# Products with a square of zeros in four of five attention steps of a fused layer kernel

## The chip, the cores and the metric

The kernel runs on one core of a Trainium2 chip. The metric is the device time of one execution, in microseconds. The core has five engines with instruction streams of their own, which wait for each other by semaphores: PE (TensorE, matrix products, which write to eight banks of PSUM), DVE (VectorE), ACT (ScalarE), POOL (GpSimd) and SP (SyncE, which only issues transfers here).

## The reference, cut to what matters

```python
x = L0_attn_x                                   # (8, 512, 256)
# attention: 16 heads of 16, causal
q, k, v = heads(layernorm(x) @ W_qkv + b_qkv)
scores = einsum('bhqd,bhkd->bhqk', q, k) * 16 ** -0.5
attn = softmax(where(causal, -inf, scores))
x = x + einsum('bhqk,bhkd->bhqd', attn, v) @ W_out + b_out
# experts: each token takes the best 2 of 8
xn = layernorm(layernorm(x)) * gamma + beta     # the inner one also feeds the residual
cw = weights_of_top_2(softmax(xn @ gate_w))
out = sum_e cw[e] * (gelu(xn @ w1[e] + b1[e]) @ w2[e] + b2[e])
return x + layernorm(x) + out
```

## The kernel before

It has three stages. First, for each of the 8 batches, the input is normalised, turned and projected to queries, keys and values. Then comes the attention, in 32 units (`UNITS`) of four heads of a batch, u = 0 to 31. Then the experts, tile by tile of gathered tokens. Side work of the attention stage (output projection, norms, gate, splitting of the experts' weights in two halves of 16 bits) is spread between its units.

The order of the work in the attention is written by hand: `at(tick, stage, n)` puts every piece of work on a clock of ticks, 48 a unit, and each engine goes through the sorted list and does its part of each piece. An engine never leaves its order: an instruction that waits holds up all behind it.

In a unit there are five steps, `combo(u, i)` with i from 0 to 4. Each makes on PE, in this order:

- `scores_T` (line 641): transposed scores of unit u for one pair of heads, into a bank of 4, 5 and 6 in turn. ACT takes the exponential of them (lines 897 and 900);
- `maxima_ready`: a wait until DVE has taken the maxima from the pair of banks (0 and 1, or 2 and 3) that the next products overwrite (semaphore `maxed`), and at a unit's start until its queries and keys have come (`qk_in`);
- `maxima_scores` twice (line 613): scores of the unit that comes 11 steps later. DVE reduces them to row maxima (lines 1227 to 1233), which are needed before the exponentials of that unit;
- `scores_T` again, for the other pair (line 641);
- `maxima_masks` (line 626): the causal mask is added to the maxima's banks by a product with the identity. Only then may DVE begin on them.

The products of `scores_T` and `maxima_scores` use the upper or the lower half of the array's 128 rows (their heads' features, 48 or 50 rows of a half), and each step takes the halves in the order lower, upper, lower, upper or the reverse, so that neighbours lie in different halves. Those of line 626 use all rows.

Between the steps stands `weigh(u - 1, kt)` (line 685), four times a unit: exponentials times values in f32, four products of 32 columns of the array, accumulated in bank 7 (`O_BANK`), from `start` at kt = 0 to `stop` at kt = 2. The first waits until ACT has copied out what the unit before left in the bank (`copy_o`, line 912, semaphore `o_copied`). In ticks of a unit: steps at 2, 11, 20, 30, 39; weigh at 6, 16, 24, 34; `copy_o(u - 1)` at 41. Side work on PE: `out_proj` (line 697), `turn_x` (705), `gate` (713), `count` (723), and `top_turn` (661), the turning of the next unit's maxima.

```python
def combo(u, i):
    if i == 0:
        w.wait_ge(sem("top_in"), 16 * PAIR * (u + 1))
    ...
    scores_T(u, 2 * i, number)
    if later < UNITS:
        maxima_ready(later, slot)
        maxima_scores(later, slot, 1)
        maxima_scores(later, slot, 0)
    scores_T(u, 2 * i + 1, number + 1)
```

Of the kernel before, what the change touches and what calls it, by code (L numbers as in the profile page):

```python
# [10 lines left out]
F16 = mybir.dt.float16  # L11
# [3 lines left out]
P = 128  # L15
# [46 lines left out]
def build(nc, t):  # L62
    B, T, D = t["L0_attn_x"].shape
    E, _, F = t["L0_ffn_w1"].shape
# [5 lines left out]
    TT = T // P  # L70
# [3 lines left out]
    NG = H // HG  # L74
# [41 lines left out]
    with ctx:  # L116
        sems = {}

        def sem(name):
            if name not in sems:  # L120
                sems[name] = ctx.enter_context(nc.semaphore(name))
            return sems[name]
# [16 lines left out]
        arena = ctx.enter_context(nc.sbuf_tensor("arena", [P, WORDS], F32))  # L139
        banks = ctx.enter_context(nc.psum_tensor("banks", [P, 8, 512], F32))  # L140


        keep = Area(arena, 0, 3088)
        ident = keep.take(P)
        ident_h = keep.take(P // 2, F16)
        mask_b = keep.take(P // 2, BF16)
        upper_b = keep.take(P // 2, BF16)
        ones_b = keep.take(P // 2, BF16)
        prefer = keep.take(E)
        gamma = keep.take(D)  # L150
        beta = keep.take(D)
# [298 lines left out]
        TURNS, O_BANK = (4, 5, 6), 7  # L450
# [30 lines left out]
        def turn_bank(number):  # L481
            return banks[:, bank_of[number], :]

        def turn_free(number):

            return sem(uses[before_use[number]][2]), uses[before_use[number]][3]
# [24 lines left out]
        def v_and_ones(u, kt, h):  # L511

            return v_blocks[u % 2][:, kt, h:V_WIDE:HG]
# [35 lines left out]
        def tensor(pe):  # L549
            w = Once(pe)  # L550
# [49 lines left out]
            def maxima_ready(u, slot):  # L600
                w.wait_ge(sem(f"qk_in{u % 4}"), 128 * (u // 4 + 1))
                r = max_use(u, slot)
                if r >= 2:
                    w.wait_ge(sem("maxed"), r - 1)

            def maxima_scores(u, slot, j):

                half = slice(HALF_ROWS * j, HALF_ROWS * j + STACK)
                bank = max_banks(u, slot)[:, j, :]
                blocks = (((0, 1, 0), (1, 1, 2 * P)) if slot == 4 else ((slot // 2, 3, 0),) if slot % 2 == 0 else  # L610
                          ((slot // 2, 2, 0), (slot // 2, 0, 3 * P)))
                for h, qt, to in blocks:
                    pe.matmul(bank[:, to:to + (qt + 1) * P], q_st[u % 4][half, h, qt * P:qt * P + P],  # L613
                              k_st[u % 4][half, h, 0:(qt + 1) * P], start=(to == 0), stop=False, skip_group_check=True)

            def maxima_masks(u, slot):
                for j in range(PAIR):
                    bank = max_banks(u, slot)[:, j, :]
                    if slot == 4:
                        masked = bank.rearrange("p (h k) -> p h k", h=2)[:, :, P:2 * P]  # L620
                    elif slot % 2 == 0:
                        masked = bank[:, 3 * P:T]
                    else:
                        masked = bank[:, 2 * P:T].rearrange("p (h k) -> p h k", h=2)
                    mask = mask_b if len(masked.shape) == 2 else mask_b.unsqueeze(1).broadcast_to([P, 2, P])
                    m = pe.matmul(masked, ident_h, mask, start=False, stop=True, skip_group_check=True)  # L626
                m.then_inc(sem("scored"), 1)
# [7 lines left out]
            def scores_T(u, i, number):  # L635
                j, blocks = E_USES[i]
                half = slice(HALF_ROWS * j, HALF_ROWS * j + STACK + TOPS)
                if before_use[number] is not None:
                    w.wait_ge(*turn_free(number))
                for h, kt, to in blocks:  # L640
                    m = pe.matmul(turn_bank(number)[:, to:to + T - kt * P], k_st[u % 4][half, h, kt * P:kt * P + P],  # L641
                                  q_st[u % 4][half, h, kt * P:T], start=True, stop=True)
                m.then_inc(sem("scored_T"), 1)

            def combo(u, i):

                if i == 0:
                    w.wait_ge(sem("top_in"), 16 * PAIR * (u + 1))
                number = first_use[("combo", (u, i))]
                later, slot = divmod(M_SLOTS * u + i + AHEAD, M_SLOTS)  # L650
                scores_T(u, 2 * i, number)
                if later < UNITS:
                    maxima_ready(later, slot)
                    maxima_scores(later, slot, 1)
# [3 lines that stand above are left out]
                    maxima_masks(later, slot)  # L658
# [15 lines left out]
            def weigh(u, kt):  # L674
                w.wait_ge(sem("masked"), 3 * u + (3 if kt == 2 else 2))
                if kt == W_ORDER[0]:
                    w.wait_ge(sem("ones_set"), 1)
                    w.wait_ge(sem(f"v_in{u % 2}"), 16 * (u // 2 + 1))
                    if u > 0:
                        w.wait_ge(sem("o_copied"), u)  # L680
                    else:
                        w.wait_ge(sem("first_top_copied"), 1)
                for h in range(HG):
                    a, width = PT_AT[kt], T - kt * P
                    m = pe.matmul(banks[32 * h:32 * h + 32, O_BANK, kt * P:T], v_and_ones(u, kt, h),  # L685
                                  p_T[u % 2][:, h, a:a + width], start=(kt == W_ORDER[0]), stop=(kt == W_ORDER[-1]),
                                  tile_position=(0, 32 * h))
                m.then_inc(sem("weighed"), 1)

            def out_proj(b, half):  # L690
# [111 lines left out]
            for stage, n in timetable:  # L802
                if stage == "combo":
                    combo(*n)
                elif stage == "top_turn":
                    top_turn(n)
                elif stage == "weigh":
                    weigh(*n)
                elif stage == "out_proj":
                    out_proj(*n)  # L810
                elif stage == "turn_x":
                    turn_x(*n)
                elif stage == "gate":
                    gate(n)
                elif stage == "count":
                    count(n)
                elif stage == "turn":
                    turn_tokens(n)
                elif stage == "hidden":
                    hidden(*n)  # L820
                elif stage == "expert_out":
                    expert_out(*n)
# [770 lines left out]
        def gpsimd(g):  # L1593
            w = Once(g)
            own = Steps(sem("pool_steps"))
            own.mark(g.memset(ident, 0.0))
            own.mark(g.memset(ident_h, 0.0))
            own.mark(g.memset(mask_b, 0.0))
            own.mark(g.memset(ones_b, 1.0))
            m = own.mark(g.memset(upper_b, 1.0))  # L1600
            w.wait_ge(own.sem, m)
            g.affine_select(out=ident, in_=ident, compare_op=ALU.not_equal, fill=1.0, base=0, pattern=[[-1, P]],
# [343 lines left out]

        block = ctx.enter_context(nc.Block())
        block.tensor(tensor)
        block.scalar(scalar)
        block.vector(vector)  # L1950
        block.gpsimd(gpsimd)
        block.sync(sync)

# [22 lines left out]
```

## Time and profile before

| | us |
|---|---|
| median of 3 runs | 992.68 (991.67 to 997.17) |
| span of the profiled execution | 991.0 |
| first to last `copy_o` (line 912) | 142.8 to 548.5 |
| PE busy | 872.7 |
| DVE busy | 722.9 |
| ACT busy | 587.6 |
| POOL busy | 461.7 |
| granted TensorE clock, mean | 0.901 |

The runs' times are of whole executions, the span is from the first to the last instruction of the profiled one; the profile gives no other time for that execution, and its span lies 1.7 us under the median. A profile shows each engine's busy time, what ended each of its idle times, and the clock that TensorE was granted, as a share of full speed. That clock has two levels, 1.00 (2.4 GHz) and 0.50 (1.2 GHz); a value between them is a mean over a stretch with both. Matmuls overlap, and the time shown for one holds its way through the array: the distance between the starts of neighbours tells what each takes of the engine.

### The profile page before, as it was taken

How to read it: one execution, taken by the hardware profiler on the slowest of the kernel's cores; microseconds unless marked ns; L12 is line 12 of the kernel's file. 1: busy time of each engine (PE TensorE's matmuls, PEld its weight loads, DVE VectorE, ACT ScalarE, POOL GpSimd, SP SyncE). 2: the span in 40 equal slices, each digit the busy share in tenths (PEclk: the TensorE clock that was granted, in tenths of full speed). 3: DMA queues.
4: the chain of work that ended last, by engine and by line, in shares of the span. 5: the costliest groups of instructions: out<-in, count | busy, mean ns of one | idle time of the engine just before them, and what ended most of it. 6: DMA issues, size and time to landing. Idle time of an engine off the chain costs nothing.

```text
span 991.0 us, 21222 instructions
## 1 busy us (share of the span) xinstructions
PE 872.7 (88%) x6870; PEld 576.0 (58%) x6870; DVE 722.9 (73%) x1658; ACT 587.6 (59%) x1079; POOL 461.7 (47%) x561
## 2 busy tenths in 40 slices
PE   4999988787788888897878898989989999999996
PEld 3655422242433434352424686879869989989875
DVE  6578878758578797969893785885766766666664
ACT  2776566656678686858776562554544455445453
POOL 2000123334425747655667546574476464544441
PEclk9999977876887978677987997999989999999998
DMA  9988667654857676575727452242223232323231
GB/s 213 293 275 256 207 180 220 177 139 120 215 168 225 172 189 183 159 191 150 201 77 232 125 120 39 46 85 51 47 36 54 50 49 46 56 50 50 36 52 19
DMA packets 146327, 130.09 MB, mean 131 GB/s; under 512 B 59344, under 2 KB 128848, under 8 KB 146096
## 3 DMA queue, kind: packets, MB, share of 16 engines
q1 hardware_dynamic: 115648, 87.51, 31.8%
q0 software_dynamic: 15680, 18.95, 12.0%
q10 hardware_dynamic: 14896, 22.28, 7.1%
q8 instruction: 62, 1.02, 0.4%
q14 instruction: 41, 0.34, 0.1%
HBM read 83.63 MB, written 44.80 MB: 130 GB/s over the span
## 4 chain that ended last, share of the span: by engine, by line
PE 49%; DVE 17%; issue 10%; DMA 9%; POOL 6%; SPq 5%; ACT 3%; POOLq 1%; ACTq 0%; another core or an unknown queue 0%; DVEq 0%
PE banks L769 15%; PE banks L787 14%; PE banks L582 4%; PE banks L697 3%; PE banks L685 3%; DVE arena L1230 3%; PE banks L641 2%; PE banks L572 2%; DVE weights L1384 2%; DMA weighed_values<-arena 2%; POOL out L1702 2%; DVE arena L1232 2%; POOL slot_tokens L1649 2%; PE banks L626 2%; DMA inverse_sums<-arena 2%
## 5 line engine op out<-in xcount | busy, mean ns | idle before, releaser
L991 ACT ACTIVATE arena<-banks,arena 128x256 f32<-128x256 f32 (+1 forms) x312 | 152.2, 541 | 192.9 <-issue 126.8
L769 PE MATMUL banks<-arena,weights 128*128 128x256 f16 (+1 forms) x1872 | 207.4, 266 | 11.5 <-issue 8.6
L787 PE MATMUL banks<-weights,arena 128*128 x1704 | 197.5, 275 | 3.6 <-DVE arena L1514 2.6
L769 PEld LDWEIGHTS banks<-arena,weights 128*128 x1872 | 174.0, 98 | 39.5 <-issue 16.2
L1702 POOL DMA_INDIRECT out<-arena x71 | 115.6, 1628 | 168.4 <-DVE arena L1525 131.8
L787 PEld LDWEIGHTS banks<-weights,arena 128*128 128x128 f16 x1704 | 166.4, 99 | 26.9 <-issue 6.4
L641 PE MATMUL banks<-arena 50*128 50x128 f16 (+3 forms) x512 | 126.4, 352 | 37.9 <-DMA arena<-arena 12.2
L1512 DVE TENSOR_SCALAR arena<-arena 128x512 f16<-128x512 f32 (+1 forms) x156 | 77.1, 494 | 70.6 <-ACT arena L991 58.9
L613 PE MATMUL banks<-arena 48*128 48x384 f16 (+3 forms) x512 | 103.1, 345 | 26.4 <-DVE arena L1233 9.3
L1514 DVE SCALAR_TENSOR_TENSOR arena<-arena 128x512 f16<-128x512 f32 (+1 forms) x156 | 111.0, 711 | 5.6
L641 PEld LDWEIGHTS banks<-arena 50*128 50x128 f16 x512 | 39.1, 102 | 128.7 <-issue 43.3
L900 ACT ACTIVATE arena<-banks,arena 128x512 f32<-128x512 f32 x128 | 82.1, 686 | 35.5 <-PE banks L641 35.1
L1230 DVE TENSOR_REDUCE arena<-banks 128x2 f32<-128x1024 f32 x64 | 77.9, 1217 | 26.3 <-PE banks L626 25.6
L900 ACT ACTIVATE weights<-banks,arena 128x512 f32<-128x512 f32 x128 | 80.5, 682 | 15.2 <-PE banks L641 11.6
L1232 DVE TENSOR_REDUCE arena<-banks 128x2 f32<-128x768 f32 x64 | 60.9, 951 | 35.7 <-PE banks L626 29.4
L1678 POOL DMA_INDIRECT arena<-token_rows,arena x71 | 76.0, 1070 | 20.4 <-issue 18.6
L1649 POOL DMA_INDIRECT slot_tokens<-arena x64 | 67.2, 1049 | 22.5 <-issue 16.9
L1663 POOL TENSOR_SCALAR_AFFINE_SELECT arena<-arena 128x512 f32<-128x512 f32 (+1 forms) x80 | 46.6, 601 | 61.1 <-ACT arena L900 59.5
L1663 POOL TENSOR_SCALAR_AFFINE_SELECT weights<-weights 128x512 f32<-128x512 f32 (+1 forms) x80 | 45.8, 590 | 58.7 <-ACT weights L900 53.8
L1525 DVE SCALAR_TENSOR_TENSOR arena<-banks,arena 128x256 f32<-128x256 f32 x71 | 31.4, 480 | 49.8 <-PE banks L787 41.0
L626 PE MATMUL banks<-arena 128*128 128x256 bf16 (+1 forms) x320 | 63.6, 287 | 0.0
L685 PE MATMUL banks<-arena 128*32 128x256 f32 (+3 forms) x512 | 59.2, 541 | 4.3 <-POOL arena L1663 2.2
(190 smaller groups left out, 1338.9 us busy)
## 6 DMA issues: line engine op xcount, KB each, us to landing
weights<-in_L_ffn_w ACTq DMA_DIRECT2D x16, 1024.0 KB, 7.8
arena<-in_L_ffn_w SPq DMA_DIRECT2D x32, 512.0 KB
qk_parts<-weights SPq DMA_DIRECT2D x64, 128.0 KB
arena<-qk_parts SPq DMA_DIRECT2D x128, 64.0 KB, 3.2
weighed_values<-arena SPq DMA_DIRECT2D x32, 256.0 KB
token_rows<-arena SPq DMA_DIRECT2D x12, 512.0 KB, 4.3
arena<-qk_parts SPq DMA_DIRECT2D x128, 32.0 KB, 3.3
arena<-weighed_values SPq DMA_DIRECT2D x32, 128.0 KB
```

What stands on the lines that cost most here:

```text
L613: pe.matmul(bank[:, to:to + (qt + 1) * P], q_st[u % 4][half, h, qt * P:qt * P + P], k_st[u % 4][half, h, 0:(qt + 1) * P], start=(to == 0), ...
L641: m = pe.matmul(turn_bank(number)[:, to:to + T - kt * P], k_st[u % 4][half, h, kt * P:kt * P + P], q_st[u % 4][half, h, kt * P:T], start=T ...
L685: m = pe.matmul(banks[32 * h:32 * h + 32, O_BANK, kt * P:T], v_and_ones(u, kt, h), p_T[u % 2][:, h, a:a + width], start=(kt == W_ORDER[0]) ...
L769: m = pe.matmul(bank[:, c * TILE:c * TILE + WIDTH[j]], w1[:, k, wp, f:f + P], xp[:, k, 0:WIDTH[j]], start=(i == 0), stop=(i == len(terms) ...
L787: m = pe.matmul(bank[:, c * D:(c + 1) * D], hp[:, f, c * P:(c + 1) * P], w2[:, f // (FC // 2), wp, f % (FC // 2), :], start=(f == 0 and i ...
L900: act.activation(p_T[u % 2][:, PAIR * h + j, PT_AT[kt]:PT_AT[kt] + T], bank, ACT.Exp, scale=EXP_SCALE).then_inc(sem("exped"), 1)
L991: m = act.activation(h_32[r % 2][:, c, 0:WIDTH[j]], banks[:, 1 + c2, c * TILE:c * TILE + WIDTH[j]], ACT.Gelu, bias=b1_now[j % 2][:, 2 * c2 ...
L1230: m = v.tensor_reduce(out[:, :, slot // 2, 3], pair, AX.X, ALU.max, negate=True)
L1514: v.scalar_tensor_tensor(h_low[:, pair, width], h_32[r % 2][:, :, width], SCALE_H, h_high[:, pair, width], ALU.mult, ALU.subtract).then_in ...
L1649: g.indirect_dma_start(slots_dram[:, :], bass.IndirectOffsetOnAxis(slot_index[b % 2][:, tt, k:k + 1], 0), token_of[:, TT * b + tt:TT * b + ...
L1663: m = g.affine_select(out=area, in_=area, compare_op=ALU.is_ge, fill=0.0, base=0, pattern=pattern, channel_multiplier=-1)
L1702: g.indirect_dma_start(acc_dram[:, :], bass.IndirectOffsetOnAxis(slot_of(j, c), 0), y[j % 2][:, c, :], None, compute_op=ALU.add).then_inc( ...
```

## The change

A square of zeros (`zeros_h`, 128 by 128, 16 bits) is laid into the arena by GpSimd at the start. In `combo`, between the first `scores_T` and `maxima_ready`, PE makes two products of it with the mask, of 512 columns and all 128 rows each, into bank 7. Where the bank holds sums of `weigh` they are added to it, and being zero leave them as they are. At i = 0, and in unit 0, the bank is between two uses: there they overwrite it, and wait before that until `copy_o` has taken out what the unit before left (`o_copied` at u - 1; for u < 2 `first_top_copied`). Left out are step 4 of every unit but the first, and from unit 7 on step 3 of each batch's last unit and steps 0 and 1 of its first, where side work stands. That leaves 5 steps in unit 0, 4 in each of units 1 to 6, and from unit 7 on 3 in seven units, 2 in six and 4 in twelve: 110 steps, 220 products.

```diff
-        keep = Area(arena, 0, 3088)
+        keep = Area(arena, 0, 3088 + P // 2)
...
+        zeros_h = keep.take(P // 2, F16)
...
+            def add_zeros(u, i):
+
+                side_work = u >= 2 * NG - 1 and (u % NG, i) in ((3, 3), (0, 0), (0, 1))
+                if side_work or (i == 4 and u > 0):
+                    return
+                alone = u == 0 or i == 0
+                if alone:
+                    if u < 2:
+                        w.wait_ge(sem("first_top_copied"), 1)
+                    else:
+                        w.wait_ge(sem("o_copied"), u - 1)
+                for _ in range(2):
+                    pe.matmul(banks[:, O_BANK, :], zeros_h, mask_b.unsqueeze(1).broadcast_to([P, TT, P]),
+                              start=alone, stop=alone, skip_group_check=True)
+
             def combo(u, i):
...
                 scores_T(u, 2 * i, number)
+                add_zeros(u, i)
                 if later < UNITS:
                     maxima_ready(later, slot)
...
-                                  tile_position=(0, 32 * h))
+                                  tile_position=(0, 32 * h), skip_group_check=True)
...
+            own.mark(g.memset(zeros_h, 0.0))
```

The first place is a step with i = 0, on PE, in the middle of the attention. L641 is `scores_T`, L613 `maxima_scores`, L626 `maxima_masks`, L685 `weigh`; sizes are those of what is written. Before:

```order
L641 MATMUL banks<-arena 128x512 [waits exped,top_in]
L613 MATMUL banks<-arena 128x384 [waits maxed]
L613 MATMUL banks<-arena 128x128
L613 MATMUL banks<-arena 128x384
L613 MATMUL banks<-arena 128x128
L641 MATMUL banks<-arena 128x512 [waits exped]
L626 MATMUL banks<-arena 128x256 x2
L685 MATMUL banks<-arena 32x512 [waits o_copied,v_in1,masked]
```

The same kind of step in the changed kernel, whose lines are numbered anew (642 is the old 641, 614 the old 613, 627 the old 626, 702 the old 685; 658 are the zeros):

```order
L642 MATMUL banks<-arena 128x512 [waits exped,top_in]
L658 MATMUL banks<-arena 128x512 [waits o_copied]
L658 MATMUL banks<-arena 128x512
L614 MATMUL banks<-arena 128x384 [waits maxed]
L614 MATMUL banks<-arena 128x128
L614 MATMUL banks<-arena 128x384
L614 MATMUL banks<-arena 128x128
L642 MATMUL banks<-arena 128x512 [waits exped]
L627 MATMUL banks<-arena 128x256 x2
L702 MATMUL banks<-weights 32x512 [waits v_in0,masked]
```

The zeros stand where the wait for `maxed` stood, behind the first `scores_T`; the wait for `o_copied` has moved from the first `weigh`, behind the step, to the zeros, in front of the maxima's products and the second `scores_T`.

The second place is a step with i = 2 of the changed kernel, on PE, with `weigh` before it:

```order
L702 MATMUL banks<-arena 32x384 x4
L642 MATMUL banks<-arena 128x128 [waits exped]
L642 MATMUL banks<-arena 128x384
L658 MATMUL banks<-arena 128x512 x2
L614 MATMUL banks<-arena 128x256 [waits maxed]
L614 MATMUL banks<-arena 128x256 x3
```

Here nothing but the two products is new, and they wait for nothing of their own.

## Rows read from the trace of the kernel before

**Rows 1.** Windows: busy time of PE, its instructions, granted clock, DMA share, GB/s

```profile
131.00:549.00 418.00, 347.02 (x2649) 0.80 0.63 176
```

**Rows 2.** Windows, two batches of four units; PE, PEld, DVE, ACT, POOL busy, then the same

```profile
392.70:450.50 57.80, 51.36 (x354) 23.66 (x354) 47.58 (x93) 41.94 (x73) 34.92 (x45) 0.73 0.64 175
450.50:503.20 52.70, 42.75 (x361) 19.30 (x361) 47.31 (x100) 39.87 (x71) 32.55 (x47) 0.90 0.61 167
```

**Rows 3.** Waits of PE, 131 to 549 us: total us, times, longest

```profile
PE banks L641 <- DMA arena<-arena: 12.2, 7, 3.8
PE banks L613 <- DVE arena L1233: 9.3, 8, 2.5
PE banks L613 <- DVE arena L1227: 7.3, 6, 2.0
...
PE banks L613 <- DMA arena<-qk_parts: 4.9, 4, 1.9
...
PE banks L613 <- DVE arena L1230: 3.1, 4, 1.2
```

**Rows 4.** Timeline of PE in stretches at clock 1.00: start, us, instructions

```profile
310.01 0.39 PE L613 MATMUL banks<-arena 48*128 48x512 f16 x1
...
310.23 0.38 PE L613 MATMUL banks<-arena 48*128 48x512 f16 x1
310.23 0.38 PE L641 MATMUL banks<-arena 50*128 50x256 f16 x2
...
316.07 0.38 PE L641 MATMUL banks<-arena 50*128 50x128 f16 x2
316.39 0.28 PE L626 MATMUL banks<-arena 128*128 128x128 bf16 x2
316.60 0.45 PE L685 MATMUL banks<-weights 128*32 128x128 f32 x8
```

**Rows 5.** Timeline of PE in a stretch at clock 0.50

```profile
303.08 0.63 PE L641 MATMUL banks<-arena 50*128 50x128 f16 x2
303.64 0.40 PE L626 MATMUL banks<-arena 128*128 128x128 bf16 x2
303.97 0.66 PE L685 MATMUL banks<-arena 128*32 128x128 f32 x8
304.56 0.60 PE L641 MATMUL banks<-arena 50*128 50x512 f16 x1
...
305.00 0.63 PE L641 MATMUL banks<-arena 50*128 50x512 f16 x1
```

**Rows 6.** Timeline: first scores of units 2, 10 and 31, and the copy_o beside each

```profile
141.97 0.39 PE L641 MATMUL banks<-arena 50*128 50x512 f16 x1
...
142.78 0.58 ACT L912 COPY arena<-banks 128x512 f32<-128x512 f32 x1
...
241.78 0.61 PE L641 MATMUL banks<-arena 50*128 50x512 f16 x1
...
243.55 0.58 ACT L912 COPY arena<-banks 128x512 f32<-128x512 f32 x1
...
525.01 0.61 ACT L912 COPY arena<-banks 128x512 f32<-128x512 f32 x1
...
525.27 0.61 PE L641 MATMUL banks<-arena 50*128 50x512 f16 x2 [1.52 <-ACT arena L958]
```

**Rows 7.** Windows, a stretch of half-height products and one at full clock (columns of rows 1)

```profile
300.00:308.00 8.00, 8.00 (x50) 0.50 0.75 234
...
476.00:503.00 27.00, 22.38 (x197) 1.00 0.65 181
```

**Rows 8.** Windows around a stretch of full-height f32 products (columns of rows 1)

```profile
265.00:268.00 3.00, 0.76 (x7) 1.00 1.01 299
268.00:271.00 3.00, 3.00 (x8) 0.52 0.28 61
271.00:274.00 3.00, 2.81 (x23) 0.91 0.69 178
```

## The prediction

> **What bounds the kernel now.** The change acts only on PE in the attention, so I read that stretch first, by the windows from 131 to 549 us. The reader is to see three numbers: 418 us long, PE busy 347.0 of them, so idle 71.0, and a granted clock of 0.80, which with levels of 1.00 and 0.50 means that 0.40 of the stretch, 167 us, ran at 1.2 GHz [rows 1]. PE is the fullest engine, but not alone: in the two batches of four units that I looked at side by side, DVE is busy 47.6 and 47.3 us of 57.8 and 52.7 [rows 2]. The same four units' work took 5.1 us less at a mean clock of 0.90 than at 0.73 [rows 2]: the clock matters, but by much less than its own ratio, since part of the time goes to DVE, ACT and transfers.
>
> Then I read the waits of PE, because the zeros are free only while it waits where they stand, in front of the maxima's products of line 613. Those products wait for DVE (9.3, 7.3 and 3.1 us) and for queries and keys (4.9): 24.6 us in all, in 22 waits. The rest of the idle time lies elsewhere, the largest piece being 12.2 us at line 641 for the maxima's transfer [rows 3]. Last I read the timeline of single steps at either clock, for what one product and one change of shape take.
>
> **What goes in: the price of one step's zeros.** At 2.4 GHz a product of 512 columns takes 0.22 us of PE, by the starts 310.01 and 310.23 of two neighbours [rows 4]. Two of them are 0.44. But three more things follow from where they stand.
>
> (a) At 310.23 a product of line 613 and those of line 641 start together: they use different halves of the array's rows and run side by side [rows 4]. The zeros need all rows and stand between the first scores and the first maxima's product, so that pair is pulled apart. The order was two pairs side by side (2 x 0.22). Now it is scores alone, zeros, the two maxima's products beside each other (they too lie in different halves), scores alone: 3 x 0.22 and the zeros. So 0.22 more.
>
> (b) Going from half-height to full-height products costs something by itself: scores of 512 columns start at 316.07, the mask behind them at 316.39, 0.32 instead of 0.22; and the mask's 256 columns, worth 0.11, hold the next kind up until 316.60, 0.21 [rows 4]. That is 0.10 for each change of shape, and the zeros bring two, one in front and one behind: 0.20.
>
> Together 0.44 + 0.22 + 0.20 = 0.86 us a step at 2.4 GHz. At 1.2 GHz: a product of 512 columns is 0.44 (304.56 to 305.00); the changes of shape are 303.64 - 303.08 - 0.44 = 0.12 and 303.97 - 303.64 - 0.22 = 0.11, taken as 0.12 [rows 5]. So 0.88 + 0.44 + 0.24 = 1.56 us.
>
> [...]
>
> With 110 such steps the price on PE is 95 us if all run at 2.4 GHz, 172 us if all run at 1.2, and 125 at today's mix (0.60 and 0.40). I forecast a mix of 0.72 and 0.28 (below): 110 x (0.72 x 0.86 + 0.28 x 1.56) = 116 us.
>
> **The wait that moves.** At i = 0 the zeros wait for `copy_o`, which before was waited for only by the first `weigh`, behind the step. For unit 2, the first of the 24 units that have such a wait, the copy ends at 143.36, 1.39 us behind the start of the scores; for unit 10 it is 2.35 us; for unit 31, the last, 0.35 [rows 6]. Behind the waiting zeros stand the maxima's products, on which DVE waits, and the second scores, on which ACT waits. Bounds: nothing, if PE comes so late that the copy is done, and 24 x 2.35 = 56 us. I take 10, nearer to the lower end: read in this way, units between those three are mostly under 1.4 us late, and PE will be later than now.
>
> **What covers it.** At least the 24.6 us of waits in the very place [rows 3]; at most all 71.0 us of PE's idle time [rows 1], since an engine that is late finds other results ready too. I take 55, above the middle, because most releasers (DVE, ACT, transfers) don't get later at once. If that cover is gone, each further step costs its full 0.86.
>
> **What the clock gives back.** [...] I expect 0.86 instead of 0.80. The time at 1.2 GHz then falls from 0.40 to 0.28 of the stretch, by 50 us, and the work in it takes half: 25 us. By the two batches it is less: 5.1 us for 0.17 [rows 2] makes 1.8 for 0.06, times 418 / 54 = 7.7, so 14 us. I take 20. The ends are 0, if the clock stays, and 84 us (half of 167), if PE were always at 2.4 GHz and the only bound.
>
> Edits that cost nothing: one more memset on GpSimd among five, while the input is still under way; the 64 words of the arena, which only shift addresses; `skip_group_check`, which changes no instruction. DVE, ACT and the transfer queues keep their order.
>
> **Sum.** 116 + 10 - 55 - 20 = +51 us on a profiled span of 991.0, so 1042; the median of the runs shown lies 1.7 above that span: **1043.5 us**.
>
> **The rivals.**
>
> *The clock holds, and the zeros lie in waits (faster).* PE stays at 2.4 GHz throughout the attention. For it: zeros fill exactly such gaps as that of 265 to 268, after which the clock fell [rows 8], and 476 to 503 shows that a stretch at 1.00 with PE busy 22.4 of 27.0 us exists in this kernel [rows 7]. Against it: only 24.6 us of waits lie at the place, and at full clock DVE's 47 us in 53 become the bound [rows 2]. Price: the zeros 95, less the whole idle time 71, leave 24; the clock gives 5.1 us for 0.17, so 6.0 for 0.20 and 46 over 7.7 batches. Together -22: 971 us. It decides from the point where cover and clock together exceed 95 us. [...] Chance 0.13.
>
> *It comes out even.* The same, with half of that gain from the clock (23): 24 - 23, so 994 us. Chance 0.08.
>
> *The clock gets worse.* Steps pulled apart, or zeros that don't count as activity, keep PE at 1.2 GHz more often, say a clock of 0.70. For it: a PE busy all the time at 0.50 [rows 7]. Price: 110 x (0.4 x 0.86 + 0.6 x 1.56) = 141, plus 10 for the wait, plus 0.10 x 2 x 418 / 2 = 42 for the work that slows down, less a cover of 25: +168, 1160 us. Chance 0.05.
>
> **How the numbers follow.** The forecast has the rest, 0.74. Its own ends: cheap zeros with most of the idle time as cover, 95 + 0 - 71 - 20 = +4; and today's mix with little cover, 125 + 16 - 55 - 0 = +86. As the first rival and its even neighbour hold 0.21 below it, the range of 8 in 10 begins at 992 (it leaves out about 0.15 there) and ends at 1080 (it leaves out the last rival). About 0.5%, 5 us, is what a measurement of this kernel can tell from no change. Faster by more than that: 0.13. Within: 0.08, the even case and nearly nothing of the forecast's low end. Slower: 0.79.
>
> **What would show it.** Right: `copy_o` of the last unit ends near 600 instead of 549 us, and what comes after is as long as before. In the attention a granted clock above 0.80, near 0.86, and PE idle for much less than 71 us; in a step at 2.4 GHz about 0.86 us more between the first scores and the mask; waits of the zeros for line 912's successor at i = 0 of some units; idle time of DVE and ACT that ends with PE's mask and scores, larger than before. Wrong: a clock near 1.00 with no more time of DVE and ACT waiting for PE (first rival), a clock at 0.75 or less (last rival), or maxima's products that still run beside the scores.

## The result and the profile after

The changed kernel takes 1011.91 us (median of 4 runs, 1007.34 to 1022.11) against 992.17 for the kernel before (4 runs): 1.0194 times as long, 95% interval 1.0145 to 1.0242. Forecast were 1043.5 us. The direction was right, the size was not: +20 us instead of +51. Measured again beside the last experiments it took 1009.08 us, 1.0200 times the kernel before (1.0119 to 1.0281). Ratios and intervals leave out executions more than 1.5% above the fastest of the same kernel, while medians hold all of them, so that the median of `half_height` below, with three of six left out, lies further above the kernel before than its ratio says.

The first profiled execution of it was the slowest of the four, 1022.11 us with a span of 1020.3; the second has a span of 1003.4. I read both. The page of the first, engines and clock:

```profile
PE 928.2 (91%) x7090; PEld 580.6 (57%) x7090; DVE 731.4 (72%) x1658; ACT 596.8 (58%) x1079; POOL 463.7 (45%) x562
...
PEclk9999879898897889789898999899999999999999
```

The windows over the attention, from 131 us to the last `copy_o` (columns of rows 1), of the first profile, where that one starts at 576.0:

```profile
131.00:578.00 447.00, 396.49 (x2856) 0.89 0.59 167
```

and of the second, where it starts at 559.8:

```profile
131.00:561.00 430.00, 378.74 (x2821) 0.92 0.60 171
```

Before: 418 us, PE busy 347.02, clock 0.80 [rows 1]. So the attention, counted from 131 us, is 29 or 12 us longer, PE is busy 49.5 or 31.7 us more, and the clock is 0.89 or 0.92. Part of the distance between the two profiles lies ahead of this window or in its first microseconds: the first `copy_o` starts at 147.0 and 138.4 us, against 142.8 before. From the first to the last `copy_o` it is 429.0 and 421.4 us against 405.7, so 23 and 16 longer. From the start of the last `copy_o` to the end it is 444.3 us in the first profile (1020.3 - 576.0), 443.6 in the second and 442.5 before (991.0 - 548.5): nearly all of the loss lies ahead of that point.

The waits of PE there, first profile (columns of rows 3):

```profile
PE banks L658 <- ACT arena L929: 27.3, 18, 2.9
PE banks L642 <- ACT arena L975: 5.9, 5, 1.5
...
PE banks L642 <- DMA arena<-arena: 2.0, 3, 1.3
PE banks L614 <- DVE arena L1247: 1.7, 2, 1.3
```

Line 929 is `copy_o`, formerly 912; 614 are the maxima's products, formerly 613. Their waits for DVE, 19.7 us in three rows before [rows 3], are down to the 1.7 of the last row, and the maxima's transfer at the scores from 12.2 to 2.0. In their place stands the moved wait, the first row, with 27.3 us in 18 waits; 24 steps have it.

The names 2.4 and 1.2 GHz stand here for the clock's two levels. Of the 836 windows of 0.5 us from 131 to 549 us before, 485 show 1.00, 306 show 0.50, none less, and 45 a value between. At 1.00 a product of 512 columns takes 0.215 us of PE (half of the two zeros' 0.43 below), 2.4 columns in a ns; at 0.50 it takes 0.44 [rows 5], 1.2 in a ns.

One step with zeros at 2.4 GHz, second profile (scores 642, zeros 658, maxima 614, scores 642, masks 627, weigh 702):

```profile
164.64 0.39 PE L642 MATMUL banks<-arena 50*128 50x128 f16 x2
164.97 0.61 PE L658 MATMUL banks<-arena 128*128 128x512 bf16 x2
165.50 0.39 PE L614 MATMUL banks<-arena 48*128 48x512 f16 x2
165.73 0.38 PE L642 MATMUL banks<-arena 50*128 50x128 f16 x2
166.04 0.28 PE L627 MATMUL banks<-arena 128*128 128x128 bf16 x2
166.26 0.46 PE L702 MATMUL banks<-arena 128*32 128x128 f32 x8
```

From the first scores to the masks 1.40 us. Before it was 0.22 and 0.32, together 0.54 [rows 4]. Both effects of the forecast can be read: 0.33 from scores to zeros and 0.53 from zeros to maxima (2 x 0.215 and 0.10) hold the two changes of height, and the two maxima's products now start together while the scores on either side of them run alone. The step is one with i = 1; steps of the other shapes (the second order of instructions above shows one with i = 3, not 2) take the same: 1.40 us in each of them where PE is not held up, against 0.54 to 0.55 before. At 1.2 GHz, first profile:

```profile
430.44 0.60 PE L642 MATMUL banks<-arena 50*128 50x128 f16 x2
430.98 1.04 PE L658 MATMUL banks<-arena 128*128 128x512 bf16 x2
431.95 0.61 PE L614 MATMUL banks<-arena 48*128 48x512 f16 x2
432.35 0.63 PE L642 MATMUL banks<-arena 50*128 50x128 f16 x2
432.91 0.40 PE L627 MATMUL banks<-arena 128*128 128x128 bf16 x2
```

That is 2.47 us. Before, the first scores of such a step stand just ahead of rows 5:

```profile
302.67 0.28 PE L641 MATMUL banks<-arena 50*128 50x128 f16 x1
```

and from there to the masks at 303.64 it is 0.97. The price of a step is therefore 0.86 us at 2.4 GHz and 1.50 at 1.2, against 0.86 and 1.56 in the forecast.

### The profile page after: what moved, and what is told of

Same layout as the page of the kernel before. It is cut to its first block, busy times and chain, and to the rows that moved or that the text cites. A ratio compares the mean times of both kernels' runs of the same rounds, so it can differ in the third digit from the quotient of the medians.

```text
span 1020.3 us, 21663 instructions
## 1 busy us (share of the span) xinstructions
PE 928.2 (91%) x7090; PEld 580.6 (57%) x7090; DVE 731.4 (72%) x1658; ACT 596.8 (58%) x1079; POOL 463.7 (45%) x562
## 4 chain that ended last, share of the span: by engine, by line
PE 74%; ACT 7%; DVE 6%; issue 6%; DMA 5%; SPq 1%; ACTq 0%; POOLq 0%; POOL 0%; DVEq 0%
PE banks L786 18%; PE banks L804 16%; PE banks L702 7%; PE banks L642 6%; PE banks L658 5%; PE banks L583 5%; PE banks L614 4%; PE banks L627 3%; PE banks L714 3%; PE banks L573 2%; DMA weighed_values<-arena 1%; DMA inverse_sums<-arena 1%; PE banks L752 1%; PE banks L730 1%; ACT weights L914 1%
## 5 line engine op out<-in xcount | busy, mean ns | idle before, releaser
L786 PE MATMUL banks<-arena,weights 128*128 128x256 f16 (+1 forms) x1872 | 211.6, 267 | 14.1 <-issue 12.9
L917 ACT ACTIVATE arena<-banks,arena 128x512 f32<-128x512 f32 x128 | 86.8, 688 | 45.0 <-PE banks L642 43.6
L917 ACT ACTIVATE weights<-banks,arena 128x512 f32<-128x512 f32 x128 | 84.9, 686 | 43.5 <-PE banks L642 42.7
L658 PE MATMUL banks<-arena 128*128 128x512 bf16 x220 | 76.4, 434 | 27.4 <-ACT arena L929 27.3
L1681 POOL TENSOR_SCALAR_AFFINE_SELECT arena<-arena 128x512 f32<-128x512 f32 (+1 forms) x80 | 48.7, 626 | 77.8 <-ACT arena L917 75.5
L614 PE MATMUL banks<-arena 48*128 48x384 f16 (+3 forms) x512 | 76.6, 319 | 1.7 <-DVE arena L1247 1.7
L627 PE MATMUL banks<-arena 128*128 128x256 bf16 (+1 forms) x320 | 59.2, 269 | 0.0
```

Of the source, the lines that this page charges most:

```text
L658: pe.matmul(banks[:, O_BANK, :], zeros_h, mask_b.unsqueeze(1).broadcast_to([P, TT, P]), start=alone, stop=alone, skip_group_check=True)
L786: m = pe.matmul(bank[:, c * TILE:c * TILE + WIDTH[j]], w1[:, k, wp, f:f + P], xp[:, k, 0:WIDTH[j]], start=(i == 0), stop=(i == len(terms) ...
L917: act.activation(p_T[u % 2][:, PAIR * h + j, PT_AT[kt]:PT_AT[kt] + T], bank, ACT.Exp, scale=EXP_SCALE).then_inc(sem("exped"), 1)
L1681: m = g.affine_select(out=area, in_=area, compare_op=ALU.is_ge, fill=0.0, base=0, pattern=pattern, channel_multiplier=-1)
```

## The experiments

Theory A was the forecast's account. Against it stood that the moved wait alone is the loss (B), that zeros belong in front of the wait for `maxed` and nowhere else (C), and that pulling the pair apart costs nothing (D). Ratios are to the kernel before, measured beside each.

**The wait alone.** `wait_only` leaves the products out.

```diff
-                for _ in range(2):
-                    pe.matmul(banks[:, O_BANK, :], zeros_h, ...)
```

> The zeros' waits stand where the change put them, the 220 products are left out. Theory A (the products' price on PE makes the kernel slower, less what the clock gives back; the moved wait is a smaller part): the wait for copy_o alone costs 5 to 10 us over the kernel before, 997 to 1002 us, with the clock of the attention near 0.80 or a little under. Rival B (the moved wait, 27.3 us in the profile of the change, makes all of the slowdown, and the products pay for themselves): 1010 us or more.

Measured: 994.11 us, 0.9994 (0.9954 to 1.0034): no difference. The wait is there; window and largest wait of PE in its attention:

```profile
131.00:549.00 418.00, 343.79 (x2647) 0.81 0.64 176
...
PE banks L614 <- ACT arena L926: 19.1, 12, 2.7
```

These 19.1 us took the place of other waits (DVE's at line 614 fell to 4.7 in its largest row), and the stretch is as long as before. Rival B falls, and the 5 to 10 us that theory A expected were too much as well.

**The change without step 0.** `no_first` leaves the products and their wait out at i = 0 from unit 2 on.

```diff
-                if side_work or (i == 4 and u > 0):
+                if side_work or (i == 4 and u > 0) or (i == 0 and u >= 2):
```

> The change without the products and their wait at step 0 from unit 2 on (24 of 110 steps). Theory A: the 27 us of waits go, and 24 x 0.81 us of price, but PE's own idle places come back in part and the clock gives back less: 995 to 1003 us. Rival B: with the wait gone the products that stay are a gain: 980 to 990 us, under the kernel before.

Measured: 1012.24 us, 1.016 (1.0107 to 1.0214), as slow as the change. Both expectations missed. Its attention:

```profile
131.00:569.00 438.00, 393.22 (x2791) 0.85 0.60 170
```

With 86 steps instead of 110 the clock rose only to 0.85. At that clock 131 us of the stretch ran at 1.2 GHz, 33 and 62 more than in the two profiles of the change, which is an estimated 16 to 31 us of PE, against 24 x 0.86 = 21 us of price that was saved. Why the clock stayed lower is not shown: `behind_no_first` below has the same 86 steps at 0.91.

**Behind the masks.** `behind_masks` moves the same products to the end of the step. There the neighbours, masks and `weigh`, use all rows, and no pair is pulled apart.

```diff
                 scores_T(u, 2 * i, number)
-                add_zeros(u, i)
...
                 if later < UNITS:
                     maxima_masks(later, slot)
+                add_zeros(u, i)
```

> The same steps and products, but at the end of the step, behind the masks and in front of weigh: no pair pulled apart, no further change of height, and the wait for copy_o stands directly before the weigh that has it anyway. Theory A: the price a step falls from 0.81 to 0.44 us, 110 x 0.37 = 41 us less, the moved wait's 27 us go, some cover goes too, the clock stays at 0.93 or more over the whole span: 975 to 985 us, faster than the kernel before. Rival B: 990 us, as good as without the wait. Rival C (only products in the wait for maxed fill the gaps that lower the clock; elsewhere they merely delay): clock back near 0.90, 1000 us or more.

Measured: 991.66 us, 0.9969 (0.9930 to 1.0007). That is 20 us under the change, with the same products, but not under the kernel before by what this can tell: theory A's 975 to 985 missed. Its attention, and a step at full clock:

```profile
131.00:544.00 413.00, 358.26 (x2844) 0.90 0.63 178
...
170.64 0.39 PE L642 MATMUL banks<-arena 50*128 50x512 f16 x1
...
171.18 0.39 PE L627 MATMUL banks<-arena 128*128 128x256 bf16 x2
171.41 0.59 PE L658 MATMUL banks<-arena 128*128 128x512 bf16 x2
171.93 0.88 PE L702 MATMUL banks<-arena 128*32 128x384 f32 x8
```

Scores to masks is 0.54 as before, and from zeros to weigh 0.52, of which 0.10 is the change of shape that stood behind the masks anyway. So the step pays 0.43. PE is busy 38 us less than in the first profile of the change and 20 less than in the second; 110 x (0.86 - 0.43) = 47 is what the steps alone would make. The clock lies between theirs, at 0.90. Rival C falls: here the zeros stand behind the wait for `maxed` and can't lie in it, and this is the better place. The time is the 990 us of rival B, but `wait_only` has shown that B's reason doesn't hold.

**Half-height zeros.** `half_height` takes 48 rows of the upper half for each product.

```diff
-                    pe.matmul(banks[:, O_BANK, :], zeros_h, mask_b.unsqueeze(1)...
+                    pe.matmul(banks[:, O_BANK, :], zeros_h[upper, :], mask_b[upper, :].unsqueeze(1)...
```

> The zeros' products take 48 rows of the upper half instead of all 128, in the same places, so they run beside the first scores and change no height. If the height of the products is what lifts the clock (as the stretch 300 to 308 of the kernel before says): clock of the whole span back near 0.90 (attention 0.80), time 1000 to 1020 us, since two products of 0.22 to 0.44 us and the moved wait stay. If any work lifts it: clock 0.94 or more and 990 us or less, since the price is halved.

Measured: 1031.11 us, 1.0273 (1.0204 to 1.0342), in executions of 1013.33 to 1063.24 us: the slowest but one, although a step costs only half. Its attention and one step:

```profile
131.00:584.00 453.00, 409.32 (x2843) 0.76 0.59 164
...
305.76 0.23 PE L642 MATMUL banks<-arena 50*128 50x128 f16 x1
305.77 0.39 PE L659 MATMUL banks<-arena 48*128 48x512 bf16 x1
...
306.00 0.38 PE L659 MATMUL banks<-arena 48*128 48x512 bf16 x1
...
306.74 0.28 PE L627 MATMUL banks<-arena 128*128 128x128 bf16 x2
```

It takes 0.98 us from scores to masks, 0.44 more than before, the zeros beside scores and maxima. But the clock of the attention is 0.76, under the 0.80 of before. The first expectation was the nearer one, and its time was exceeded: with products of all rows in these places the clock was 0.89 and 0.92, with as many products of 48 rows it was 0.76, though PE was busy 409 of 453 us. The change's products had a square of zeros as one operand, and with them the clock was above the 0.80 of before; the mask, their other operand, is not zero, so nothing is said of products with zeros alone.

Rows 7 call 300 to 308 a stretch of half-height products, and the expectation above leans on it. In it half-height products fill only about 2.6 of the 8 us; most of the rest are masks and `weigh`, whose products take all 128 rows and 32 columns of the array each:

```profile
300.71 1.94 PE L685 MATMUL banks<-arena 128*32 128x512 f32 x8
...
306.11 1.51 PE L685 MATMUL banks<-arena 128*32 128x384 f32 x8
```

What that stretch shows is a PE that is busy throughout, mostly with products of all rows, at 1.2 GHz, so it says nothing for height. Only `half_height` changes the zeros' height, and there the 48 rows also let the zeros run beside other products; the two are not told apart.

**Pulled apart, without zeros.** `pulled_apart` exchanges the two maxima's products of the kernel before.

```diff
-                    maxima_scores(later, slot, 1)
                     maxima_scores(later, slot, 0)
+                    maxima_scores(later, slot, 1)
```

> The kernel before, without zeros, with its two maxima's products of a step exchanged, so that the first scores and the maxima's product behind them use the same half of the array, as do the last two. That prices the pulling apart alone: 0.22 us a step at 2.4 GHz and 0.44 at 1.2, in 149 steps that have maxima's products, 46 us of PE at the old mix of clocks. Theory A: it is a part of the slowdown that nothing gives back, since no activity is added, and fewer half-height products a microsecond lower the clock: 1010 to 1030 us, clock of the whole span 0.89 or less. Rival D (pulling apart is hidden, the change's price lies in the zeros' own columns): under 1000 us.

Measured: 993.25 us, 1.0015 (0.9983 to 1.0048): no difference. Two steps of it, with first scores and masks of each:

```profile
311.73 0.23 PE L641 MATMUL banks<-arena 50*128 50x128 f16 x1
...
312.52 0.29 PE L626 MATMUL banks<-arena 128*128 128x128 bf16 x2
...
329.37 0.23 PE L641 MATMUL banks<-arena 50*128 50x128 f16 x1
329.38 0.39 PE L613 MATMUL banks<-arena 48*128 48x512 f16 x1
...
329.92 0.29 PE L626 MATMUL banks<-arena 128*128 128x128 bf16 x2
```

The second step takes 0.55 us, and its first maxima's product starts 0.01 behind the scores, beside them as before. That is the common case: where PE is not held up, steps of every shape take 0.55 us at 2.4 GHz and 0.97 to 0.98 at 1.2, against 0.54 to 0.55 and 0.97 before. The first step takes 0.79, but the kernel before has that too, without the exchange:

```profile
479.02 0.23 PE L641 MATMUL banks<-arena 50*128 50x128 f16 x1 [0.17 <-ACT arena L900]
...
479.50 0.39 PE L641 MATMUL banks<-arena 50*128 50x128 f16 x2
479.82 0.29 PE L626 MATMUL banks<-arena 128*128 128x128 bf16 x2
```

There it is 0.80, with the second scores 0.48 behind the first. So the exchange pulled nothing apart, and the run prices nothing: the expectation's premise was wrong, and rival D stays untested by it. The attention's clock is 0.79 against 0.80 before; that fewer half-height products in a microsecond lower it, as the expectation has it, no run shows.

**In front of the first scores.** `before_scores` has the same products at the step's start.

```diff
+                add_zeros(u, i)
                 scores_T(u, 2 * i, number)
-                add_zeros(u, i)
```

> The same products in the same steps, in front of the first scores. The pair stays together, but a further change of height is paid: 0.44 + 0.10 = 0.54 us a step, against 0.44 behind the masks and 0.81 in the change. Theory A: 110 x 0.1 = 11 us more PE than behind the masks, 990 to 1003 us. Rival D: as slow as the change, 1008 us or more.

Measured: 1003.69 us, 1.0119 (1.0080 to 1.0158), just above theory A's 1003 and under rival D's 1008. Window and first wait of its attention, and the zeros of one step with the scores behind them:

```profile
131.00:556.00 425.00, 354.53 (x2847) 0.91 0.61 173
...
PE banks L658 <- ACT arena L929: 50.3, 24, 4.3
...
172.29 0.61 PE L658 MATMUL banks<-arena 128*128 128x512 bf16 x2
172.83 0.23 PE L642 MATMUL banks<-arena 50*128 50x128 f16 x1
```

The zeros hold the scores up by 0.54 us, as expected, and the step behind them is as long as before, with its pairs side by side (0.54 to 0.55 us in every shape). In the change the same two products cost 0.86. The 0.32 between them is the pulling apart (0.22) and the second change of height (0.10), so as a price on PE rival D falls. PE is as little busy as behind the masks (358.3), at nearly the same clock. What it loses is the wait for `copy_o`: here it stands in front of everything of the step, 50.3 us in 24 waits, and it is not all displaced, as PE is idle 70.5 us against 54.7 behind the masks. So the place was cheap for the products and dear for the wait; of the kernel's time, how much the pulling apart makes by itself is not shown.

**Behind the maxima.** `behind_maxima` puts them between the maxima's products and the second scores.

```diff
                     maxima_scores(later, slot, 0)
+                add_zeros(u, i)
                 scores_T(u, 2 * i + 1, number + 1)
```

> The same products, behind the maxima's products and in front of the second scores, so behind the wait for maxed and no longer in front of it. A pair is still pulled apart (the other one) and the height still changes twice more. Theory A (the price is set by what the zeros pull apart, not by the wait they stand at): as slow as the change, 1005 to 1020 us. Rival C (in front of the wait part of the price is covered): slower than the change by up to the 25 us of waits that stood at line 613 before, 1020 to 1040 us.

Measured: 1004.32 us, 1.0138 (1.0080 to 1.0195). Its attention:

```profile
131.00:556.00 425.00, 383.57 (x2831) 0.92 0.62 173
```

Rival C had it slower than the change, which it is not; it lies just under theory A's 1005. A step takes 1.40 us as in the change.

**More and fewer products.** `one`, `three` and `four` are counts in the loop, `for _ in range(...)`; the first two behind the masks, the last in the change's place. `behind_no_first` is `behind_masks` without step 0 from unit 2 on. `change_again` is the change unaltered.

> Behind the masks, one product a step instead of two. Theory A: half the price (24 us of PE) and less of the clock, between 0.90 and 0.943: 985 to 994 us, hardly to be told from two. If the clock needs but little more, 985; if it needs both products, 994.

> Behind the masks, three products a step. One gave a clock of 0.928 and two 0.943 over the span, at the same time. If the third gives as little, its price of 24 to 48 us of PE is no longer given back: 995 to 1005 us.

> The change with four products a step instead of two. If price and clock's return are linear: 47 us more of PE at 2.4 GHz, less what the clock still gives (from 0.938 to at most 1.00): 1025 to 1045 us. If the clock goes to 1.00 throughout the attention, the lower end.

> Behind the masks, two products, none at step 0 from unit 2 on (86 steps). There the wait for copy_o is the one that weigh has anyway, so only 24 x 0.44 us of price go, and a little of the clock: 986 to 993 us.

> The change itself once more, beside the others on the same chip: 1007 to 1015 us, and a profile of a more usual execution than the first (whose own time was 1022.11, the slowest of four): clock of the span 0.945 to 0.95.

| kernel | us | ratio (interval) | window of the attention, us from 131 | clock in it | PE busy in it |
|---|---|---|---|---|---|
| before | 992.17 | | 418 | 0.80 | 347.0 |
| behind_one | 991.27 | 0.9967 (0.9942 to 0.9991) | 418 | 0.87 | 350.0 |
| behind_masks (two) | 991.66 | 0.9969 (0.9930 to 1.0007) | 413 | 0.90 | 358.3 |
| behind_no_first | 992.53 | 0.9984 (0.9951 to 1.0017) | 412 | 0.91 | 347.5 |
| behind_three | 996.78 | 1.0030 (0.9998 to 1.0062) | 421 | 0.93 | 372.2 |
| change_again | 1009.08 | 1.0200 (1.0119 to 1.0281) | 430 | 0.92 | 378.7 |
| four_products | 1040.32 | 1.0486 (1.0440 to 1.0532) | 464 | 0.94 | 421.3 |

All five times lie in the ranges expected (`change_again` had a span's clock of 0.957, above the 0.945 to 0.95 expected). Behind the masks the clock of the profiled executions rises by 0.07 with the first product, by 0.03 with the second and by 0.03 with the third. The first two about pay for themselves; the third may be a small loss, though its interval doesn't clear 1. In the change's place 220 more products cost about 30 us, which is `four_products` against `change_again`. `behind_one` is the only kernel whose interval lies under 1, by 0.3%, less than the bound of 0.5% set ahead: I call none of them faster.

`behind_no_first` and `no_first` are the cleanest pair on the place. Both have the same 172 products in the same 86 steps, and in both the wait for `copy_o` stands at the first `weigh` as in the kernel before. The attention of `behind_no_first`:

```profile
131.00:543.00 412.00, 347.51 (x2799) 0.91 0.65 178
```

Against 438 us, PE busy 393.2 and a clock of 0.85 in `no_first`. The kernels take 992.53 and 1012.24 us, 0.9984 and 1.0160 times the kernel before. So the place of the products makes the loss with no moved wait in either: the steps alone are 86 x 0.43 = 37 us of PE apart.

That what follows the attention took 446.5 and 446.3 us (989.7 - 543.2 and 993.8 - 547.5) in the profiles of `behind_masks` and `behind_one`, 4 more than before, I can't explain from these runs.

## Why the prediction was right in its sign and wrong in its size

The sum of the forecast, term by term, with what the two profiles of the change show:

| term, us | forecast | first profile | second profile |
|---|---|---|---|
| price of the steps on PE | +116 | +106 | +99 |
| moved wait | +10 | +27 | +30 |
| cover: idle time before, less the other idle time now | -55 | -48 | -50 |
| what the clock gives back (the rest) | -20 | -56 | -67 |
| attention longer by | +51 | +29 | +12 |

The price is 105.5 x (0.78 x 0.86 + 0.22 x 1.50) and 103 x (0.84 x 0.86 + 0.16 x 1.50), by the clocks 0.89 and 0.92: of the 110 steps' zeros those of 4.5 and 7 lie ahead of 131 us. The cover is 71.0 - (50.5 - 27.3) and 71.0 - (51.3 - 30.0). The clock's term is what PE's busy time would have grown by (the price) less what it grew by: 106 - 49.5 and 99 - 31.7. It is a rest, and takes up whatever the other terms miss. The 0.86 under the forecast's 20 us was the author's estimate: no run shows it or what it was taken from, and the two profiles of the change show 0.89 and 0.92.

**What held.** That PE pays for the zeros and the kernel gets slower; the price of a step, with its three parts, to 0.01 us at 2.4 GHz; the cover as counted in idle time, 48 and 50 against 55; that the losses lie in the attention, whose last `copy_o` was expected near 600 and started at 576.0 and 559.8.

**The step that failed is "What the clock gives back".** It put the clock at 0.86 and the return at 20 us. The clock went to 0.89 and 0.92: the time at 1.2 GHz fell from 167 us to 98 and 69, by 69 and 98 instead of 50. And I took less than half of it as saved (20 of 50), by the two batches of rows 2, which differ by 5.1 us at clocks 0.17 apart. That comparison told the length of four units, in which DVE and transfers have their share, while the term was to be PE's time: with PE busy 89% and 88% of the changed attention, half of the fall in the time at 1.2 GHz, 35 and 49 us, is the estimate of what it got back. That alone is 15 and 29 us more than the forecast's 20.

Of the rest, 22 and 18 us, most is cover that idle time doesn't show. The step at 479.02 above took 0.25 us too long with no idle time recorded in it: its second scores came late, but the products before them were still on their way through the array, so PE counts as busy. In the kernel before 46 of the steps that lie wholly at one clock took over 0.04 us longer than the usual time of their kind, idle time taken off, 16.8 us together; in the two profiles of the change it was 27 steps each, with 3.9 and 4.4 us. These 12 to 13 us of short waits the zeros covered too, and the forecast's term **"What covers it"**, which ended at the idle 71.0 us, had no place for them. The last 6 to 9 us stay open.

What lifts the clock is not shown. In the profiled executions it was higher with zeros of all rows than the 0.80 before: 0.87, 0.90 and 0.93 with one, two and three behind the masks, 0.94 with four in the change's place; with 48 rows, in `half_height`, it was 0.76. Rows 8 have f32 products of all rows (lines 697 and 713) from 267.89 to 273.22, and the clock rises from 0.52 to 0.91 over them. But from 275 on the same kind of product (line 697, until 277.66) and `weigh` behind it keep PE busy throughout, at the lower level (columns of rows 1):

```profile
275.00:278.00 3.00, 3.00 (x11) 0.50 0.98 303
```

So neither these rows nor 300 to 308 tell what kind of work goes with a higher clock.

**The moved wait** was sized at 10 and is 27.3 and 30.0 in the profiles, and yet costs nothing in the kernel without zeros: `wait_only` is as fast as the kernel before, since its waiting displaces other waiting. `no_first`, which has the zeros but not this wait, is no faster than the change. Wait and cover together were forecast at -45 and came out at -21 and -20; this error has the other sign than that of the clock and hid part of it.

**The first rival**, faster at 971 us, needed the clock at 1.00 and all 71.0 us of idle time as cover. The clock stopped at 0.89 and 0.92 and the cover at 48 and 50. Its even neighbour, 994 us, failed in the same way. The last rival, a clock of 0.70, did not come about, but `half_height`, at 0.76, is a case in which more products go with a lower clock.

## What to carry to other kernels

Extra products have a price in the place where they stand, also where the clock is higher with them (here 0.85 to 0.94 with zeros of all rows, against 0.80 before). Here pulling apart products that ran side by side, and two more changes between half and full height, doubled it from 0.43 to 0.86 us a step. Look for a place beside neighbours of their own shape, here behind the masks; even there they only came out even (0.9969 times the kernel before with two). As an estimate, put the clock's return, where PE is nearly always busy (here 89% and 88%), at half of the time that leaves the lower level (here 35 and 49 us). Remember the short waits that don't show as idle time and yet can cover work: the second scores of the step at 479.02 start at 479.50, 0.25 us late, while the maxima's product of 479.25 shows 0.38 us and so still fills the time. A wait that moves to another instruction of the same engine may show up large in the table of waits and cost nothing, as the 19.1 us of `wait_only` did; leave the work out and keep the wait to find out.

## What was not expected of the hardware

- With 220 added products of 48 rows the attention ran at a clock of 0.76 with PE busy 409 of 453 us; with 220 of 128 rows and a square of zeros as one operand it ran at 0.89 and 0.92, with PE busy 396 of 447 and 379 of 430.
- In `pulled_apart` the maxima's product written behind the scores uses the same half of the array, and still a maxima's product starts 0.01 us behind them and steps take 0.55 us, as if the product of the other half had gone ahead. The rows don't name the half, so which one started first can't be told; this stays open.
